# Gated cross-attention and table-coded FFN: the bias of the exponential is made on Pool from a plain minimum

## The edit

The vector engine's `tensor_scalar` with an accumulated minimum, which added log(PMAX) to every element, becomes a `tensor_reduce` with `min` into a column `least`. Pool waits for it and writes `least` + log(PMAX) into the column `ebias`. The vector engine's wait for `probs_ready` is now Pool's. Pool does the bias of a unit ahead of the other work that it has beside that unit.

```diff
-        unused = vTint[:, 0:2, :]
+        least = [sb(f"least{i}", [P, 1], fp32) for i in range(2)]
         ebias = [sb(f"ebias{i}", [P, 1], fp32) for i in range(2)]
...
+            def bias_unit(u):
+                pool.wait_ge(s["least_ready"], u + 1)
+                if u >= 2:
+                    pool.wait_ge(s["probs_ready"], u - 1)
+                pool.tensor_scalar(ebias[u % 2][:, :], least[u % 2][:, :], 1.0, math.log(PMAX), ALU.mult, ALU.add).then_inc(s["bias_ready"], 1)
+
             for u in range(NT * H):
-
+                bias_unit(u)
                 beside(*divmod(u, H))
...
             def max_unit(u):
                 dve.wait_ge(s["scores_ready"], u + 1)
                 if u >= 2:
-
                     dve.wait_ge(s["bias_ready"], u - 1)
-                    dve.wait_ge(s["probs_ready"], u - 1)
-                nc.vector.tensor_scalar(unused[:, u % 2, :], S[u % 2][:, :], math.log(PMAX), None, ALU.add, ALU.min,
-                                        accum_out=ebias[u % 2][:, :]).then_inc(s["bias_ready"], 1)
+                nc.vector.tensor_reduce(least[u % 2][:, :], S[u % 2][:, :], AX.X, ALU.min).then_inc(s["least_ready"], 1)
```

More of the change, by code:

```diff
@@ L168, in gated_cross_attention_and_lut_ffn @@
             qproj_ready q_step quant_step qparts_ready qT_ready qT_stored
-            scores_ready bias_ready probs_ready rowsT_ready pv_ready
+            scores_ready least_ready bias_ready probs_ready rowsT_ready pv_ready
             o_step onorm_ready oT_stored attn_ready x1_ready ln_step yn_ready yT_stored
```

## What the kernel has to compute

```python
q = _fq_sym(q * scale, axis=-1); k = _fq_sym(k, axis=-1); v = _fq_sym(v, axis=2)
attn = softmax(einsum('bhqd,bhkd->bhqk', q, k), axis=-1)
s = maximum(max(attn, axis=-1, keepdims=True) / 255.0, 1e-08)
attn = clip(round(attn / s), 0.0, 255.0) * s
x = x + tanh(g_xattn[0]) * (einsum('bhqk,bhkd->bhqd', attn, v) merged @ Wp + bp)
gate = layernorm(x) @ lut[gate_idx].T; up = layernorm(x) @ lut[up_idx].T
x = x + tanh(g_ffn[0]) * ((silu(gate) * up) @ lut[down_idx].T)
```

## Where the time went without the edit

| | before |
|---|---|
| time, median of 3 runs | 380.76 us (380.3 to 381.57) |
| the profiled execution: time, span | 382.19 us, 380.4 us |
| granted TensorE clock, mean | 0.812 |
| busy: PE, DVE, ACT, POOL | 288.9, 272.4, 198.4, 48.9 us |
| ACT's `probs` waited for DVE's minimum | 52.4 us, 77 times |
| PE's scores waited for ACT's `probs` | 24.4 us, 45 times |

### One profiled run, no edit

One profiled execution on the slowest core, in us unless ns is written; L12 is line 12 of the kernel. 1 busy time (PEld: TensorE's weight loads), 2 busy tenths in 40 slices (PEclk: granted clock), 3 DMA queues, 4 the chain that ended last, 5 costly groups with the idle time before them and its releaser, 6 DMA issues.

```text
span 380.4 us, 9359 instructions
## 1 busy us (share of the span) xinstructions
PE 288.9 (76%) x3752; PEld 220.0 (58%) x3752; DVE 272.4 (72%) x627; ACT 198.4 (52%) x372; POOL 48.9 (13%) x83
## 2 busy tenths in 40 slices
PE   7766555449804999997888878788788778877887
PEld 7446534237603778755666656575476566565766
DVE  0799475428802878867698798879879879879463
ACT  1176412125501546466577576757757757757411
POOL 5121143006000003000300210030030030000000
PEclk9998756555655558758699699899989989989999
DMA  7779889979999946556669959766776856778700
GB/s 230 239 167 131 104 173 118 113 131 142 157 115 111 141 99 107 121 94 139 97 145 153 140 127 136 170 114 136 180 113 138 154 127 151 144 148 140 126 14 14
DMA packets 141930, 50.37 MB, mean 132 GB/s; under 512 B 136768, under 2 KB 140224, under 8 KB 141504
## 3 DMA queue, kind: packets, MB, share of 16 engines
q1 hardware_dynamic: 139936, 48.35, 72.9%
q10 hardware_dynamic: 1952, 1.44, 1.3%
HBM read 14.11 MB, written 2.11 MB: 43 GB/s over the span
## 4 chain that ended last, share of the span: by engine, by line
PE 39%; DMA 25%; DVE 17%; issue 13%; ACT 3%; SPq 2%; POOL 0%; DVEq 0%; ACTq 0%
DMA idx_dram<-idx 14%; PE S L933 10%; DVE vTint L697 10%; PE W L1010 8%; DMA probsT<-probs 8%; PE W L979 7%; PE W L991 4%; DMA idx_sb<-idx 3%; PE O L960 3%; PE W L1022 2%; ACT probs L438 2%; SPq L239 2%; PE W L877 2%; PE S L1010 1%; PE PT L951 1%
## 5 line engine op out<-in xcount | busy, mean ns | idle before, releaser
L438 ACT ACTIVATE probs<-S,ebias 128x1024 uint16<-128x1024 f32 x128 | 142.7, 1115 | 67.1 <-DVE vTint L697 52.4
L697 DVE TENSOR_SCALAR_CACHE_REDUCE vTint<-S 128x1024 f16<-128x1024 f32 x128 | 156.3, 1221 | 25.2 <-PE S L933 23.3
L933 PE MATMUL S<-keysT,queriesT 128*128 128x512 f16 x256 | 91.0, 442 | 30.7 <-ACT probs L438 24.4
L960 PEld LDWEIGHTS O<-vint,probsT 128*128 128x128 f16 x1024 | 46.3, 100 | 50.2 <-issue 17.7
L667 DVE TENSOR_SCALAR hot<-spread,group_sb 128x1280 bf16<-128x1280 bf16 (+3 forms) x60 | 30.8, 555 | 46.7 <-PE W L979 41.1
L979 PE MATMUL W<-pickers,hot 128*128 128x16 bf16 (+1 forms) x1608 | 48.9, 174 | 19.9 <-issue 18.8
L979 PEld LDWEIGHTS W<-pickers,hot 128*128 128x128 bf16 (+1 forms) x1608 | 47.1, 104 | 23.7 <-issue 21.2
L960 PE MATMUL O<-vint,probsT 128*128 128x16 f16 x1024 | 45.9, 172 | 16.5 <-DMA probsT<-probs 12.9
L933 PEld LDWEIGHTS S<-keysT,queriesT 128*128 128x128 f16 x256 | 17.3, 100 | 37.8 <-ACT probs L438 30.7
L321 POOL TENSOR_TENSOR zdiv<-z,zinv 128x256 f32<-128x256 f32 x7 | 4.4, 622 | 220.5 <-DVE zinv L649 220.5
L1010 PE MATMUL W<-yT,wg 128*128 128x128 f32 x160 | 29.5, 313 | 3.0 <-DVE hT L760 2.6
(11 more groups left out here) (122 smaller groups left out, 315.2 us busy)
## 6 DMA issues: line engine op xcount, KB each, us to landing
spread<-idx_dram SPq DMA_DIRECT2D x24, 344.0 KB, 14.4
idx_sb<-idx SPq DMA_DIRECT2D x3, 688.0 KB, 13.1
probsT<-probs SPq DMA_TRANSPOSE x128, 2.8
idx_dram<-idx SPq DMA_DIRECT2D x3, 344.0 KB, 22.8
ctxT_sb<-ctxT SPq DMA_DIRECT2D x2, 512.0 KB, 8.7
x_sb<-x SPq DMA_DIRECT2D x1, 1024.0 KB, 10.6
out<-x SPq DMA_DIRECT2D x8, 128.0 KB, 2.0
wkv_sb<-Wkv ACTq DMA_DIRECT2D x2, 256.0 KB, 6.9
```

Source lines behind the costliest of these rows:

```text
L438: nc.scalar.activation(probs[u % NPB][:, :], S[u % 2][:, :], ACT.Exp, bias=ebias[u % 2][:, :], scale=-1.0, accum_out=psum_of_exp[t % 2][:, ...
L697: nc.vector.tensor_scalar(unused[:, u % 2, :], S[u % 2][:, :], math.log(PMAX), None, ALU.add, ALU.min, accum_out=ebias[u % 2][:, :]).then_ ...
L933: last = nc.tensor.matmul(S[u % 2][:, c * HALF:(c + 1) * HALF], queriesT[t % 2][:, h, :], keysT[:, h // 2, c * HALF:(c + 1) * HALF], start ...
L960: last = nc.tensor.matmul(O[:, h * D:(h + 1) * D], probsT[u % NB][:, i, :].bitcast(fp16), vint[:, i, h * D:(h + 1) * D], start=(i == 0), s ...
```

## A guess before measuring

The prediction took the vector engine's busy time and the latency of the scores-minimum-exponential loop to bound the kernel. Its terms +8.4, +10 and -9.6 us made about +9 us, so 390 us, 8 times in 10 between 380.5 and 401.

## Timing with the edit

Run time went up by 3.2%.

| | before | after |
|---|---|---|
| time, median | 381.16 us | 397.61 us (392.76 to 403.01) |
| ratio, with 95% interval | | 1.032 (1.0261 to 1.0379) |
| the profiled execution: time, span | 382.19, 380.4 us | 403.01, 401.3 us |
| busy: PE, DVE, ACT, POOL | 288.9, 272.4, 198.4, 48.9 us | 294.1, 271.0, 198.9, 75.0 us |

The kernel became slower, by some 12 us (1.032 times 381).

The account below looks back on a forecast made before the run.

Parts of the forecast that it names:

- Half of some 80 units pay about 0.25 us of latency for the Pool operation: Between minimum and exponential: Pool operation and second hand-over delay half the units paced by loop or vector engine, +10 us.
- Pool's quantisation between the biases costs 1.2 us in each of seven tiles: Pool's in-order work around units 6 to 8: biases wait for the inverse and quantisation, exponentials start later, +8.4 us.
- The plain minimum takes 0.12 us off each of some 80 units: On the vector engine: 1185 ns reduction replaces 1221 + 83 ns of minimum and accumulator read, -9.6 us.
- The sum: Whole kernel: +8.4 us quantisation, +10 us latency and -9.6 us minimum, together about +9 us, so 390 us.
- The way to the other side: Column costs 0.15 us, TensorE hides detour and quantisation, 0.12 us saved on some 60 units: about 375 us; faster 0.11.

Follow-up runs that it names:

- Pool beside the path: Changed kernel with quantisation at heads 7, 8, 9 and 10, ScalarE taking the reduction's column without log(255), Pool's 128 operations kept: 380.81 us, ratio 0.9999.

## Looking back

### Why the prediction came out as it did

The main cause: the change puts a second engine between the minimum and the exponential, and that latency is on the loop that sets the pace. The loop has two score buffers, so one turn, for two units, is scores, minimum, bias, exponential, scores. It took 3.17 us before and 3.43 us after. In two kernels whose quantisation stood later in Pool's program, the one with the Pool operation on the path took 390.5 us, and the one that kept the operation but let ScalarE read the reduction's column, without the constant, 380.8 us: 8 to 10 us for 0.26 us per turn. A second such Pool operation on the path, a further 0.28 us per turn, cost a further 8 us (398.2 us).

Point by point:

- **Half of some 80 units pay about 0.25 us of latency for the Pool operation, +10 us.** The mechanism and the size held: 8 to 10 us. The half was assumed without a reason. The trace gives one: a turn serves two units, so the delay is paid once for two. In all 64 turns 0.26 us would be 17 us, and a little over half of that is paid; that other waits end last in the rest is inferred. The Pool operation itself took 0.19 to 0.20 us, the lower end of the estimate of 0.2 to 0.4 us. Nearly all of it is a fixed cost: 256 columns in a `tensor_scalar` of Pool took 0.41 us, so by an estimate from these two durations one column more costs about 1 ns.
- **Pool's quantisation between the biases costs 1.2 us in each of seven tiles, +8.4 us.** The place was right and the size was wrong. Pool did wait for `zinv`, the inverse that the vector engine makes after unit 7's minimum, in front of unit 6's bias, and ScalarE did idle 3 us there. But with the quantisation moved to where no bias waits for the inverse the kernel was only some 2 us faster (390.5 us; ratio 1.022 instead of 1.027, with intervals that overlap), and with that wait alone put back 3.6 us slower again. The step that failed is taking an exponential's delay for the tile's: from tile 2 on TensorE is in the projection and the FFN at that moment and comes to the next scores just as late without the delay (0.10 us of 3.01 us was left in tile 4). The cost is in the first two tiles, where TensorE idled 2.0 and 0.4 us. Unit 8's bias was late too (0.8 us in the trace of the change), but the runs do not price it separately.
- **The plain minimum takes 0.12 us off each of some 80 units, -9.6 us.** Wrong in both its parts. The plain reduction of PSUM took 1221 ns, exactly as long as the minimum with the constant; the 1185 ns that the prediction used are of a reduction from SBUF. And the accumulator's read of 83 ns must not be added to the minimum: it ran within the minimum's row (237.88 to 237.96 us, the minimum until 237.97 us), and other work of the vector engine started together with it. With the plain reduction and no Pool operation the loop's turn took 3.16 us, against 3.17 us before. That kernel's gain was 2.5 us by the ratio (interval 0.8 to 4.3 us) and 0.7 us by the medians of all executions, not 9.6.
- **The sum** was +9 us and 390 us. By the runs it is 8 to 10 us of hand-over, 2 to 4 us of order and at most 2.5 us of saving, which makes 8 to 14 us beside the 10 to 12 us measured (ratios 1.027 and 1.032). Two terms were too large and of opposite sign, 4 to 6 us and 7 us or more off, and nearly cancelled. That the total came so close is luck.
- **The way to the other side** (the column costs 0.15 us, TensorE hides both detour and quantisation, and the saving of 0.12 us stays) came true only in part: TensorE hid most of the quantisation, but not the hand-over.

### What to carry to other kernels

Taking work off a busy engine can cost more than it saves if the work then goes in series with it: here the addition had cost nothing beside the minimum, and leaving it out saved 0.01 us per turn, while moving it to another engine lengthened the turn by 0.26 us in all. Before counting an instruction's duration as a saving, look whether it overlaps the one before it. Count the turn of the buffer loop (here scores to scores, 3.17 us) before and after, and price a latency by the turns. A delay of an engine that does not set the pace is priced at the next instruction of the engine that sets the pace: look what that engine does at the moment, in each stage, before multiplying by the number of tiles.

### What the runs showed of the hardware

An operation with an accumulated minimum and a plain reduction, both over 128x1024 fp32 in PSUM, took 1221 ns each; the plain one over SBUF took 1185 ns. The accumulator's read of 83 ns began 0.09 us before the end of the minimum that it belongs to.

From the end of the vector engine's reduction to the start of ScalarE's exponential it took 0.03 us, and by way of a one-column Pool operation 0.30 us: 0.08 us to Pool, 0.19 us in it and 0.03 us to ScalarE.

TensorE's granted clock fell to 1.2 GHz for a few us in most tiles (in the kernel before to 0.50 from 212 to 216 us), and where it did not, the tile was shorter. In the kernel with Pool beside the path the tile from 205.5 to 234.6 us took 29.06 us at a granted clock of 1.00, and the next one 31.68 us at 0.89:

```profile
205.00:235.00 30.00, 24.24 (x252) 17.91 (x250) 27.04 (x48) 21.99 (x42) 7.12 (x24) 1.00 0.94 151
235.00:265.00 30.00, 24.59 (x227) 18.03 (x225) 24.75 (x44) 19.84 (x38) 6.62 (x22) 0.89 0.76 133
```

In the reduction without Pool one tile took 29.08 us at 1.00, between two of 31.56 and 31.70 us at 0.89. A tile at the full clock is thus some 2.6 us shorter, as much as the whole gain of the plain reduction by its ratio; differences of that size between single executions say nothing of a kernel.
